# The high fp16 half of the gelu results made by ScalarE instead of VectorE, in a mixture-of-experts kernel

## The chip, the cores and the metric

The kernel runs on one core of a Trainium2 chip. The metric is the device time of one execution in microseconds (us), from the first to the last instruction and what lies around them. A core has five engines that run their own instruction streams and meet only at semaphores: TensorE (PE in the profile, its weight loads PEld), VectorE (DVE), ScalarE (ACT), GpSimd (POOL) and SyncE (SP, here only a queue that starts transfers).

## The reference

```python
x = L0_attn_x                                     # (8, 512, 256) fp32: 4096 tokens of 256
x = _layernorm(x + _L0_attn_ref(x, ...))          # scan over time, then a 256x256 projection
x = _layernorm(x + _L0_ffn_ref(x, ...))
...
# _L0_ffn_ref: 8 experts, each token goes to 2
logits = jnp.einsum('nc,ec->ne', xf, router_w)
top_w, top_i = jax.lax.top_k(jax.nn.softmax(logits, axis=-1), 2)
top_w = top_w / jnp.sum(top_w, axis=-1, keepdims=True)
h = jax.nn.gelu(jnp.einsum('nc,ech->enh', xf, w1), approximate=False)   # 256 -> 1024
y = jnp.einsum('enh,ehc->enc', h, w2)                                   # 1024 -> 256
out = jnp.einsum('ne,enc->nc', comb, y)
```

## The kernel before

**Two halves.** The first part (up to about 120 us of the profile) does the scan, the projection, the first layernorm and the routing. The second, which the change touches, is the expert part: tokens are sorted by expert into tiles of 256 rows (`SL`). There is room for 39 tiles (`NJ`); the profiled input uses 36. After the last tile comes the second layernorm.

**fp32 products out of fp16 halves.** Every operand of a matmul is split into a high fp16 part and a low one (what the high part left over), and three products stand for one: high by high, high by low, low by high. So the weights of each expert are split once, and the gelu results of each tile are split too.

**A tile j, engine by engine.** GpSimd starts two gathers of the tile's rows (`gather`, L455), SyncE transposes them by DMA (L370), TensorE does `up(j)` (48 matmuls, L583 to L585) into banks 0 to 3, one bank per quarter q. ScalarE's `gelu` (L717) reads bank q and writes `g[:, q, :]`, 128x512 fp32. VectorE's `split` writes `hh` (high, L951) and `hl` (low, L953). TensorE does `down(j)` (48 matmuls, L602 to L604). ScalarE's `copy_y` (L726) multiplies the result by the token's gate, out of PSUM into `ys`. GpSimd's `scatter` (L477, two instructions) adds `ys` to `acc_rows` in HBM; its `gather_w` (L465, two) fetches the gates.

**Who waits for what.** gelu(j) of quarter q waits for `up_done` and for `h_ready` of the same quarter of tile j-1 (`g` has one buffer). up(j) waits until all four gelus of tile j-1 are done. down(j) waits for `h_ready` and for copy_y(j-1). scatter(j) waits for copy_y(j). The buffers `hh`, `hl`, `xg`, `xgT`, `ys` and `wsl` have two places each.

**The order on each engine** is written out by `skewed`, a software pipeline: in step s an engine runs its stages for tile s minus a lag. TensorE runs up(s-1), down(s-2). ScalarE runs gelu(s), the weight splits of the step, copy_y(s-1). VectorE runs split(s-1), then its own weight splits. GpSimd runs gather(s), scatter(s-3), gather_w(s-1).

**The weight splits.** While the first seven tiles run, the weights of experts 1 to 7 are split as well, one expert per step: on ScalarE `split_high` (L695, two instructions of 128x2048) and on VectorE `split_low` (L913, two of 128x2048). They work in one chain: `split_low` of an expert waits for its `split_high`, and the next `split_high` waits for that `split_low`.

Of the kernel before, what the change touches and what calls it, by code (L numbers as in the profile page):

```python
# [26 lines left out]
ALU = mybir.AluOpType  # L27
ACT = mybir.ActivationFunctionType
# [8 lines left out]
def later(c, ring=2):  # L37

    return not isinstance(c, int) or c >= ring
# [36 lines left out]
def build(nc, x, a, b, w_out, b_out, router_w, w1, w2, out, xh_rows, xs_rows, acc_rows, w_rows):  # L76
    B, S, D = x.shape
    E, _, H = w1.shape
    N = B * S
    NT = N // P  # L80
# [27 lines left out]
    with ExitStack() as ctx:  # L108
        def sb(name, shape, dt):
            return ctx.enter_context(nc.sbuf_tensor(name, shape, dt))  # L110

        def sem(name):
            return ctx.enter_context(nc.semaphore(name))
# [4 lines left out]
        def carve(home, cursor, shape, dt=F32):  # L118
            words = 1
            for d in shape:  # L120
                words *= d
            words = words if dt in (F32, I32, U32) else words // 2
            v = home[:, cursor[0]:cursor[0] + words]
            cursor[0] += words
            assert cursor[0] <= home.shape[-1], (cursor, home.shape)
            v = v if dt == F32 else v.bitcast(dt)
            names = "abcd"[:len(shape)]
            return v.rearrange(f"p ({' '.join(names)}) -> p {' '.join(names)}", **dict(zip(names, shape)))
# [60 lines left out]
        g = carve(arena, at, [4, 512])  # L189
        hh = [carve(arena, at, [HC, SL], F16) for _ in range(2)]  # L190
# [28 lines left out]
        hs = sb("hs", [P, 1], F32)  # L219
# [76 lines left out]
        gelu_done = sem("gelu_done")  # L296
        hh_done = sem("hh_done")
        h_ready = sem("h_ready")
        down_done = sem("down_done")
# [22 lines left out]
        def flat(v):  # L322
            return v.rearrange("p a b -> p (a b)")
# [287 lines left out]
        def _(act):  # L611
# [61 lines left out]
            for dc in range(DC):  # L673
                last = act.activation(w_aug[:, dc, P:P + E], pool6[:, 5, dc * E:(dc + 1) * E], ACT.Copy,
                                      scale=ab[:, 1, dc:dc + 1])
# [36 lines left out]
            def gelu(j, u, half):  # L712
                for q in range(4):
                    act.wait_ge(up_done, 4 * j + q + 1)
                    if not isinstance(j, int) or j >= 1:
                        act.wait_ge(h_ready, 4 * (j - 1) + q + 1)
                    act.activation(g[:, q, :], bank[q][:, :], ACT.Gelu, scale=unz[:, 0:1]  # L717
                                   ).then_inc(gelu_done, 1)

            def copy_y(j, u, half):  # L720
                act.wait_ge(down_done, j + 1)
                act.wait_ge(wsl_loaded[u], 32 * (half + 1))
                if later(j):
                    act.wait_ge(y_added, 32 * (j - 1))
                for q in range(SUB):
                    act.activation(ys[u][:, q, :], bank[6 + q][:, 0:D], ACT.Copy, scale=wsl[u][:, q:q + 1]  # L726
                                   ).then_inc(ys_ready, 1)

            def split_highs(s):
                for m in range(2):  # L730
                    split_high(m, s + 1)

            act.wait_ge(route_ready, 1)
            skewed(act, NJ, [(0, gelu), (None, split_highs), (1, copy_y)], first=E - 1,
                   last=LAST, there=tiles_used(act))

# [24 lines left out]
        def _(dve):  # L761
# [182 lines left out]
            def split(j, u, half):  # L944
                if later(j):
                    dve.wait_ge(down_done, j - 1)
                for q in range(4):
                    hi = flat(hh[u][:, 2 * q:2 * q + 2, :])
                    lo = flat(hl[u][:, 2 * q:2 * q + 2, :])
                    dve.wait_ge(gelu_done, 4 * j + q + 1)  # L950
                    dve.tensor_scalar(hi, g[:, q, :], hs[:, 0:1], None, ALU.mult).then_inc(hh_done, 1)  # L951
                    dve.wait_ge(hh_done, 4 * j + q + 1)
                    dve.scalar_tensor_tensor(out=lo, in0=g[:, q, :], scalar=hs[:, 0:1], in1=hi,  # L953
                                             op0=ALU.mult, op1=ALU.subtract).then_inc(h_ready, 1)
# [5 lines left out]

            split_low(1, 0)
            skewed(dve, NJ, [(1, split), (None, split_lows)], first=E, last=LAST, there=tiles_used(dve))

            def f_statistics(c):
# [55 lines left out]
```

## Time and profile before

| | |
|---|---|
| time, median of 3 runs | 563.92 us (562.31 to 564.61) |
| the profiled execution: its time | 564.46 us |
| its span, first to last instruction | 562.6 us |
| mean granted TensorE clock | 0.915 |
| TensorE busy | 463.5 us (82%) |
| VectorE busy | 311.9 us (55%) |
| ScalarE busy | 243.4 us (43%) |
| GpSimd busy | 324.3 us (58%) |

The busy share is a mean over parts with different limits, so each part is read by itself. In a waits row, "A <- B: 166.5, 33, 11.9" says that A's engine sat idle for 166.5 us in total until B was done, 33 times, 11.9 us at most. In a timeline, a bracket behind a row holds the idle time ahead of the instruction and what ended it; x2 merges two instructions that follow one another, so that the duration runs from the start of the first to the end of the last. The names `arena` (the home of `g`, `hh`, `hl`, `ys`, `xg`, `xgT`), `wbuf` (the weights, in fp32 and split), `pool` (PSUM banks 2 to 7) and `bank` (PSUM banks 0 and 1) stand for several tensors.

### The profile page before, as it was taken

How to read it: one execution, taken by the hardware profiler on the slowest of the kernel's cores; microseconds unless marked ns; L12 is line 12 of the kernel's file. 1: busy time of each engine (PE TensorE's matmuls, PEld its weight loads, DVE VectorE, ACT ScalarE, POOL GpSimd, SP SyncE). 2: the span in 40 equal slices, each digit the busy share in tenths (PEclk: the TensorE clock that was granted, in tenths of full speed). 3: DMA queues.
4: the chain of work that ended last, by engine and by line, in shares of the span. 5: the costliest groups of instructions: out<-in, count | busy, mean ns of one | idle time of the engine just before them, and what ended most of it. 6: DMA issues, size and time to landing. Idle time of an engine off the chain costs nothing.

```text
span 562.6 us, 12353 instructions
## 1 busy us (share of the span) xinstructions
PE 463.5 (82%) x3861; PEld 412.7 (73%) x3862; DVE 311.9 (55%) x650; ACT 243.4 (43%) x376; POOL 324.3 (58%) x285
## 2 busy tenths in 40 slices
PE   5968765261999898999999999999999999999300
PEld 4957654151788787888888888888888888888200
DVE  2484676991799885453453453453553553553083
ACT  3546445961776573332432432332333433433064
POOL 4222344105258888777676777676676776773433
PEclk9999797555999999999999999999999999999755
DMA  8998832776223354453463453453453453451394
GB/s 305 358 382 284 319 146 92 269 275 86 58 37 52 75 80 69 77 89 60 73 93 57 75 93 65 74 85 65 76 83 68 75 82 73 67 88 22 47 396 193
DMA packets 75113, 71.21 MB, mean 127 GB/s; under 512 B 47624, under 2 KB 65552, under 8 KB 75024
## 3 DMA queue, kind: packets, MB, share of 16 engines
q1 hardware_dynamic: 54128, 38.84, 23.5%
q0 software_dynamic: 16128, 18.93, 21.8%
q10 hardware_dynamic: 4832, 13.12, 6.0%
q8 instruction: 14, 0.23, 0.2%
q14 instruction: 11, 0.09, 0.1%
HBM read 39.11 MB, written 26.51 MB: 117 GB/s over the span
## 4 chain that ended last, share of the span: by engine, by line
PE 62%; DVE 12%; ACT 7%; DMA 7%; issue 5%; POOL 4%; ACTq 1%; SPq 1%; POOLq 0%; DVEq 0%
PE pool L604 10%; PE pool L602 10%; PE pool L603 10%; PE bank L583 5%; PE bank L584 5%; PE bank L585 5%; PE pool L583 5%; PE pool L585 5%; PE pool L584 5%; DMA arena<-xh_rows,idx 2%; ACT wbuf L750 2%; ACT wbuf L616 2%; DVE arena L774 2%; DMA arena<-arena 2%; POOL acc_rows L477 2%
## 5 line engine op out<-in xcount | busy, mean ns | idle before, releaser
L477 POOL DMA_INDIRECT acc_rows<-arena,idx x72 | 120.4, 1672 | 79.6 <-ACT arena L726 60.9
L951 DVE TENSOR_SCALAR arena<-arena,hs 128x512 f16<-128x512 f32 x144 | 70.8, 492 | 169.5 <-ACT arena L717 166.5
L602 PE MATMUL pool<-wbuf,arena 128*128 x576 | 157.0, 273 | 1.1 <-issue 1.1
L603 PE MATMUL pool<-wbuf,arena 128*128 x576 | 157.0, 273 | 0.0
L604 PE MATMUL pool<-wbuf,arena 128*128 x576 | 157.0, 273 | 0.0
L953 DVE SCALAR_TENSOR_TENSOR arena<-arena,hs 128x512 f16<-128x512 f32 x144 | 108.3, 752 | 5.1
L455 POOL DMA_INDIRECT arena<-xh_rows,idx x72 | 74.0, 1028 | 47.5 <-issue 44.7
L465 POOL DMA_INDIRECT wsl<-w_rows,idx x72 | 84.0, 1167 | 23.6 <-issue 21.0
L583 PE MATMUL bank<-arena,wbuf 128*128 128x256 f16 x288 | 79.7, 277 | 21.6 <-DMA arena<-arena 20.7
L726 ACT ACTIVATE arena<-pool,wsl 128x256 f32<-128x256 f32 x72 | 30.2, 471 | 145.6 <-PE pool L604 145.6
L584 PE MATMUL bank<-arena,wbuf 128*128 128x256 f16 x288 | 79.7, 277 | 0.0
L585 PE MATMUL bank<-arena,wbuf 128*128 128x256 f16 x288 | 79.6, 276 | 0.0
L583 PE MATMUL pool<-arena,wbuf 128*128 128x256 f16 x288 | 78.5, 273 | 0.0
L584 PE MATMUL pool<-arena,wbuf 128*128 128x256 f16 x288 | 78.5, 273 | 0.0
L585 PE MATMUL pool<-arena,wbuf 128*128 128x256 f16 x288 | 78.5, 273 | 0.0
L717 ACT ACTIVATE arena<-bank,unz 128x512 f32<-128x512 f32 x72 | 49.4, 687 | 53.0 <-PE bank L585 53.0
L717 ACT ACTIVATE arena<-pool,unz 128x512 f32<-128x512 f32 x72 | 49.5, 687 | 43.7 <-PE pool L585 43.0
L602 PEld LDWEIGHTS pool<-wbuf,arena 128*128 128x128 f16 x576 | 56.4, 98 | 8.0 <-issue 1.4
L603 PEld LDWEIGHTS pool<-wbuf,arena 128*128 128x128 f16 x576 | 56.4, 98 | 6.6
L604 PEld LDWEIGHTS pool<-wbuf,arena 128*128 128x128 f16 x576 | 56.4, 98 | 6.5
L583 PEld LDWEIGHTS bank<-arena,wbuf 128*128 x288 | 28.5, 99 | 26.6 <-issue 23.0
L913 DVE SCALAR_TENSOR_TENSOR wbuf<-wbuf,ws 128x2048 f16<-128x2048 f32 x16 | 36.9, 2344 | 2.6 <-ACT wbuf L695 2.5
(155 smaller groups left out, 602.3 us busy)
## 6 DMA issues: line engine op xcount, KB each, us to landing
wbuf<-L_ffn_w SPq DMA_DIRECT2D x16, 1024.0 KB, 9.0
arena<-L_attn_x SPq DMA_DIRECT2D x8, 512.0 KB, 4.5
xh_rows<-wbuf ACTq DMA_DIRECT2D x8, 512.0 KB, 3.6
wbuf<-acc_rows ACTq DMA_DIRECT2D x8, 512.0 KB, 6.5
out<-wbuf SPq DMA_DIRECT2D x8, 512.0 KB, 2.6
xs_rows<-arena ACTq DMA_DIRECT2D x4, 512.0 KB, 4.4
xs_rows<-wbuf ACTq DMA_DIRECT2D x4, 512.0 KB, 4.8
arena<-xh_rows,idx POOLq DMA_INDIRECT x72
```

The lines of the kernel that those rows point to most:

```text
L455: nc.gpsimd.indirect_dma_start(out=xg[u][:, q, :], out_offset=None, in_=xh_rows, in_offset=column(0, j, q)).then_inc(xg_loaded[u], 16)
L465: nc.gpsimd.indirect_dma_start(out=wsl[u][:, q:q + 1], out_offset=None, in_=w_rows, in_offset=column(1, j, q)).then_inc(wsl_loaded[u], 16)
L477: nc.gpsimd.indirect_dma_start(out=acc_rows, out_offset=column(2, j, q), in_=ys[u][:, q, :], in_offset=None, compute_op=ALU.add).then_inc( ...
L583: pe.matmul(o, w_hi, x_hi, start=(dc == 0), stop=False)
L584: pe.matmul(o, w_hi, x_lo, start=False, stop=False)
L585: last = pe.matmul(o, w_lo, x_hi, start=False, stop=(dc == DC - 1))
L602: pe.matmul(o, hh[u][:, hc, c], w_hi, start=(hc == 0), stop=False)
L603: pe.matmul(o, hh[u][:, hc, c], w_lo, start=False, stop=False)
L604: last = pe.matmul(o, hl[u][:, hc, c], w_hi, start=False, stop=(hc == HC - 1))
L717: act.activation(g[:, q, :], bank[q][:, :], ACT.Gelu, scale=unz[:, 0:1]).then_inc(gelu_done, 1)
L951: dve.tensor_scalar(hi, g[:, q, :], hs[:, 0:1], None, ALU.mult).then_inc(hh_done, 1)
L953: dve.scalar_tensor_tensor(out=lo, in0=g[:, q, :], scalar=hs[:, 0:1], in1=hi, op0=ALU.mult, op1=ALU.subtract).then_inc(h_ready, 1)
```

## The change

The instruction of VectorE that scales a quarter of the gelu results by `hs` and rounds it to fp16 (`hi`, into `hh`) is taken out of `split`. ScalarE makes the same values by an activation `Copy` with the scale `hs`, straight behind the gelu of that quarter. It waits for that gelu (`gelu_done`), and in its first quarter also for down(j-2), since it writes over that tile's `hh`. VectorE keeps the low part, and now waits for ScalarE's `hh_done`. No transfer and no matmul is added, removed or moved.

```diff
--- before.py
+++ after.py
@@ -716,6 +716,11 @@
                         act.wait_ge(h_ready, 4 * (j - 1) + q + 1)
                     act.activation(g[:, q, :], bank[q][:, :], ACT.Gelu, scale=unz[:, 0:1]
                                    ).then_inc(gelu_done, 1)
+                    if q == 0 and later(j):
+                        act.wait_ge(down_done, j - 1)
+                    act.wait_ge(gelu_done, 4 * j + q + 1)
+                    act.activation(flat(hh[u][:, 2 * q:2 * q + 2, :]), g[:, q, :], ACT.Copy, scale=hs[:, 0:1]
+                                   ).then_inc(hh_done, 1)
 
             def copy_y(j, u, half):
                 act.wait_ge(down_done, j + 1)
@@ -947,8 +952,6 @@
                 for q in range(4):
                     hi = flat(hh[u][:, 2 * q:2 * q + 2, :])
                     lo = flat(hl[u][:, 2 * q:2 * q + 2, :])
-                    dve.wait_ge(gelu_done, 4 * j + q + 1)
-                    dve.tensor_scalar(hi, g[:, q, :], hs[:, 0:1], None, ALU.mult).then_inc(hh_done, 1)
                     dve.wait_ge(hh_done, 4 * j + q + 1)
                     dve.scalar_tensor_tensor(out=lo, in0=g[:, q, :], scalar=hs[:, 0:1], in1=hi,
                                              op0=ALU.mult, op1=ALU.subtract).then_inc(h_ready, 1)
```

On ScalarE, at the place where the weights of expert 1 have been split and tile 1 comes next: L695 is `split_high`, L717 the gelus, L726 `copy_y`, and the bracket names the semaphores that an instruction waits for. Before:

```order
L695 ACTIVATE wbuf1<-wbuf1,ws 128x2048 [waits w_ready]
L717 ACTIVATE arena<-bank0,unz 128x512 [waits h_ready,up_done]
L717 ACTIVATE arena<-bank1,unz 128x512 [waits h_ready,up_done]
L717 ACTIVATE arena<-pool6,unz 128x512 [waits h_ready,up_done] x2
L695 ACTIVATE wbuf0<-wbuf0,ws 128x2048 [waits w_ready]
L695 ACTIVATE wbuf1<-wbuf1,ws 128x2048 [waits w_ready]
L726 ACTIVATE arena<-pool6,wsl0 128x256 [waits wsl_loaded0,down_done]
```

With the change (L722 is the new instruction, and `copy_y` is now L731):

```order
L695 ACTIVATE wbuf1<-wbuf1,ws 128x2048 [waits w_ready]
L717 ACTIVATE arena<-bank0,unz 128x512 [waits h_ready,up_done]
L722 ACTIVATE arena<-arena,hs 128x512 [waits gelu_done]
L717 ACTIVATE arena<-bank1,unz 128x512 [waits h_ready,up_done]
L722 ACTIVATE arena<-arena,hs 128x512 [waits gelu_done]
L717 ACTIVATE arena<-pool6,unz 128x512 [waits h_ready,up_done]
L722 ACTIVATE arena<-arena,hs 128x512 [waits gelu_done]
L717 ACTIVATE arena<-pool6,unz 128x512 [waits h_ready,up_done]
L722 ACTIVATE arena<-arena,hs 128x512 [waits gelu_done]
L695 ACTIVATE wbuf0<-wbuf0,ws 128x2048 [waits w_ready]
L695 ACTIVATE wbuf1<-wbuf1,ws 128x2048 [waits w_ready]
L731 ACTIVATE arena<-pool6,wsl0 128x256 [waits wsl_loaded0,down_done]
```

Four new instructions stand between that weight split and the next, one behind each gelu, and so ahead of the copy of y of tile 0, whose first row is the last one here.

On VectorE, at the place between the results of tile 1 and those of tile 2: L913 is `split_low`, L951 and L953 are the high and the low part, and the bracket names the semaphores that an instruction waits for. Before:

```order
L953 SCALAR_TENSOR_TENSOR arena<-arena,hs 128x512 [waits hh_done]
L913 SCALAR_TENSOR_TENSOR wbuf0<-wbuf0,ws 128x2048 [waits whi_done]
L913 SCALAR_TENSOR_TENSOR wbuf1<-wbuf1,ws 128x2048 [waits whi_done]
L951 TENSOR_SCALAR arena<-arena,hs 128x512 [waits gelu_done,down_done]
L953 SCALAR_TENSOR_TENSOR arena<-arena,hs 128x512 [waits hh_done]
```

With the change (L918 is now `split_low`, L956 the low part; the first row is tile 1's):

```order
L956 SCALAR_TENSOR_TENSOR arena<-arena,hs 128x512 [waits hh_done] x4
L918 SCALAR_TENSOR_TENSOR wbuf0<-wbuf0,ws 128x2048 [waits whi_done]
L918 SCALAR_TENSOR_TENSOR wbuf1<-wbuf1,ws 128x2048 [waits whi_done]
L956 SCALAR_TENSOR_TENSOR arena<-arena,hs 128x512 [waits hh_done,down_done]
L956 SCALAR_TENSOR_TENSOR arena<-arena,hs 128x512 [waits hh_done] x3
```

The instructions for the high part are gone, the low parts follow one another and wait for ScalarE's copy, and the weight splits stand where they stood. The order of TensorE, GpSimd and SyncE is the same in both kernels.

## Rows read from the trace of the kernel before

**Rows 1.** The page: busy time of each engine; TensorE clock by slice.
```profile
PE 463.5 (82%) x3861; PEld 412.7 (73%) x3862; DVE 311.9 (55%) x650; ACT 243.4 (43%) x376; POOL 324.3 (58%) x285
...
PEclk9999797555999999999999999999999999999755
```

**Rows 2.** Chain of waits, whole kernel: total us, times, longest.
```profile
DVE arena L951 <- ACT arena L717: 166.5, 33, 11.9
...
PE bank L583 <- DMA arena<-arena: 20.7, 4, 16.3
```

**Rows 3.** Windows: length, then busy us of PE, PEld, DVE, ACT, POOL; PEclk.
```profile
188.00:198.00 10.00, 8.09 (x75) 7.01 (x73) 7.58 (x10) 4.81 (x8) 8.48 (x6) 1.00 0.39 66
...
218.00:228.00 10.00, 8.05 (x74) 6.97 (x73) 2.43 (x4) 2.21 (x4) 8.17 (x7) 1.00 0.53 92
...
300.00:400.00 100.00, 100.00 (x919) 89.64 (x917) 49.10 (x80) 35.05 (x58) 70.86 (x57) 1.00 0.46 77
```

**Rows 4.** Timeline of ScalarE, from the last gelu of tile 0: start us, us, instruction.
```profile
145.90 0.69 ACT L717 ACTIVATE arena<-pool,unz 128x512 f32<-128x512 f32 x1 [0.62 <-PE pool L585]
146.49 3.88 ACT L695 ACTIVATE wbuf<-wbuf,ws 128x2048 f16<-128x2048 f32 x2
150.27 1.25 ACT L717 ACTIVATE arena<-bank,unz 128x512 f32<-128x512 f32 x2
...
152.82 3.88 ACT L695 ACTIVATE wbuf<-wbuf,ws 128x2048 f16<-128x2048 f32 x2
157.48 0.84 ACT L726 ACTIVATE arena<-pool,wsl 128x256 f32<-128x256 f32 x2 [0.77 <-PE pool L604]
```

**Rows 5.** Timeline of ScalarE: an instruction, and one that waits for it.
```profile
116.74 0.19 ACT L616 ACTIVATION_READ_ACCUMULATOR wbuf<-wbuf 128x1 f32 x1
117.02 1.92 ACT L616 ACTIVATE wbuf<-wbuf 128x2048 bf16<-128x2048 f32 x1
```

**Rows 6.** Groups of ScalarE by form: total busy us, mean ns of one.
```profile
L695 ACT ACTIVATE wbuf<-wbuf,ws 128x2048 f16<-128x2048 f32 x16 | 31.2, 1991 | 4.1 <-DVE ws L862 4.1
...
L726 ACT ACTIVATE arena<-pool,wsl 128x256 f32<-128x256 f32 x72 | 30.2, 471 | 145.6 <-PE pool L604 145.6
L750 ACT ACTIVATE wbuf<-wbuf,shift,rstd 128x256 f32<-128x256 f32 x24 | 12.4, 584 | 0.0
...
L717 ACT ACT_TABLE_LOAD x1 | 1.3, 1283 | 0.0
```

**Rows 7.** Timeline of GpSimd, from the first scatter into the steady loop.
```profile
159.14 2.49 POOL L477 DMA_INDIRECT acc_rows<-arena,idx  x1 [13.80 <-ACT arena L726]
...
168.00 2.55 POOL L455 DMA_INDIRECT arena<-xh_rows,idx  x1 [0.30 <-issue]
170.85 2.81 POOL L477 DMA_INDIRECT acc_rows<-arena,idx  x1 [0.30 <-issue]
...
193.31 1.10 POOL L455 DMA_INDIRECT arena<-xh_rows,idx  x1 [0.30 <-issue]
...
216.47 0.97 POOL L455 DMA_INDIRECT arena<-xh_rows,idx  x1 [0.30 <-issue]
217.74 1.69 POOL L477 DMA_INDIRECT acc_rows<-arena,idx  x1 [0.30 <-issue]
...
248.15 1.63 POOL L477 DMA_INDIRECT acc_rows<-arena,idx  x1 [1.65 <-ACT arena L726]
...
256.11 0.94 POOL L455 DMA_INDIRECT arena<-xh_rows,idx  x1 [0.30 <-issue]
```

**Rows 8.** Timeline of VectorE: a pair of L913, and one L951.
```profile
167.39 4.60 DVE L913 SCALAR_TENSOR_TENSOR wbuf<-wbuf,ws 128x2048 f16<-128x2048 f32 x2
...
193.11 0.49 DVE L951 TENSOR_SCALAR arena<-arena,hs 128x512 f16<-128x512 f32 x1 [2.21 <-ACT arena L717]
```

**Rows 9.** The chain that ended last: its first y copy and the first matmul of tile 8.
```profile
157.85 0.48 ACT arena L726
...
225.19 0.28 PE bank L583
```

## The prediction

> **What bounds the kernel now.** I start with the page. TensorE is busy for 463.5 us, 82% of the span, and no other engine reaches 60% [rows 1]. So the first question is where TensorE waits inside the stage that the change touches, and for whom. The windows answer it in two halves. From 300 to 400 us TensorE is busy for 100.00 of 100 us, while VectorE is busy for 49.10 and ScalarE for 35.05 [rows 3]: in the steady loop nothing that these two do is on the path. The earlier windows look different: of the ten microseconds from 188 TensorE is busy for 8.09, and of those from 218 for 8.05 [rows 3]. The waits say what is missing there: TensorE waited for the transposed tile 20.7 us in four times, of which 16.3 were the very first one, so 4.4 us fell on three later tiles [rows 2], most of it in the two windows just named: tiles 5 and 8. The same list says that VectorE waited for the gelus 166.5 us in total: its queue has room nearly everywhere.
>
> Why is the transposed tile late? The chain of waits leads back from the first matmul of tile 8 (225.19 us) through the gathers and scatters of GpSimd to ScalarE's copy of the first y at 157.85 us [rows 9]. GpSimd cannot issue its first scatter before that copy, and it has its whole backlog behind it, gather of tile 4 included. The first scatter starts at 159.14, the sixth (tile 5) at 217.74 [rows 7]: 58.6 us for five steps, 11.7 each. In the steady loop a step of six indirect DMAs runs from 248.15 to 257.05, with its pause of 0.30 some 9.2 us, and then GpSimd waits for ScalarE [rows 7]. A tile of 96 matmuls takes TensorE 96 / 919 x 100 = 10.45 us [rows 3]. So between 159 and 218 us GpSimd is slower than TensorE and eats the lead of the gathers; after the last weight split it is faster. The excess of 58.6 - 5 x 9.2 = 12.6 us stands beside VectorE's weight splits. Two L913 ran from 167.39 to 171.99 [rows 8]; the gather that began under them at 168.00 took 2.55 us instead of 0.94, and the scatter at 170.85 took 2.81 instead of 1.63 [rows 7], both as if held until an L913 ended: 2.8 us for this pair. The pair that met the first scatter cost it 2.49 - 1.63 = 0.86. That leaves 11.7 us for five later pairs, 2.34 each.
>
> **The change part by part.**
>
> *VectorE loses 144 L951 of some 0.49 us*, 70.8 us of work. In the steady loop that buys nothing, since TensorE never waits for it. While weights are split VectorE becomes idle earlier; its lead is then given back to waiting for ScalarE.
>
> *ScalarE gains 144 copies of 128x512.* No row shows this form. The nearest is L695, the same operation with a scale from SBUF, four times as long: 1.99 us. A gelu of 512 elements takes 0.69 and a copy of 256 takes 0.47 [rows 4, 6], so 0.84 us per 1000 elements; 1.99 - 1.536 x 0.844 = 0.69 us. The upper bound is L750 (two pointers, 256 elements, 0.58) plus 0.22: 0.80; the lower is what queued activations take, 1.25 - 0.69 = 0.56 us from start to start [rows 4]. I take 0.69 alone and 0.57 until the next may start. It also has to wait for its own gelu: between an instruction's end at 116.93 and the start of one that waits for it at 117.02 lie 0.09 us [rows 5]. So a gelu with its copy costs 0.69 + 0.09 + 0.57 = 1.35 us where TensorE delivers a bank every 0.69 + 0.62 = 1.31 [rows 4]: level with it. No table is loaded for it: the one load ahead of the gelus (x1) serves the copies L695 and L726 among them too [rows 6].
>
> *In the steady loop this is hidden.* ScalarE's work per tile rises from 35.05 / 100 x 10.5 = 3.7 to about 6.0 us of 10.5. up(j+1) needs the gelus of tile j, which has all of down(j-1) as cover, 5.2 us; down(j) needs the low parts and has all of up(j+1), again 5.2 us. The chain from bank to low part grows from 0.69 + 0.49 + 0.75 to 0.69 + 0.09 + 0.69 + 0.75, 0.3 us more. Cost 0, and without that cover 0.3 us per tile. The wait for down(j-2) in the first quarter is met before up(j) starts: 0.
>
> *At the start it is not hidden.* Here the gelus of tile 1 run back to back, because ScalarE came late from the weight split: 150.27 to 152.82, 2.55 us for four [rows 4]. With the change:
> - tile 0: the fourth gelu stays within 0.04 us of 145.90; its copy comes 0.78 later and the weight split at 147.29 instead of 146.49: +0.80;
> - tile 1: four pairs take 5.40 instead of 2.55 us: +2.85, so the next weight split starts at 147.29 + 3.78 + 5.40 = 156.47 instead of 152.82;
> - the weight split itself, 3.78 from start to start: ScalarE is free for the copy of y at 160.2. Before, that copy waited for TensorE until 157.48, 0.9 us after ScalarE had come free. So it starts 2.75 us later.
>
> Queued behind this copy on ScalarE are the gelus of tile 2, then weight splits; TensorE has cover for both. But GpSimd's first scatter goes from 159.14 to about 161.9, and all later gathers with it. GpSimd has no pause from there to tile 8 in which to make it up: **+2.75 us**.
>
> *What comes back on GpSimd.* A gather that began 0.20 us into an L951 (193.11 to 193.60) took 1.10 instead of 0.94 [rows 7, 8], as if held until 193.6. That is 0.16 us a hit. Between none and a hit on every second of the 30 GpSimd instructions of five steps (15 x 0.16 = 2.4 us) I take three, since an L951 is short against the 1.9 us from one GpSimd instruction to the next: **-0.5 us**. The L913 pairs stay, five after the first scatter as before. They shift against GpSimd's instructions, and that is the large unknown: a pair costs 0.86 to 2.8 us by the rows above. If the average of five moves by 0.35, that is 1.75 us either way; I take 0.
>
> The "SBUF — State Buffer" page of the Trainium skill (Who interferes with whom) says that a `tensor_scalar` may enter a mode that shuts GpSimd out, while an instruction with two SBUF inputs contends only with GpSimd's reads, which it infers descriptor generation to be free of. By that rule the blocks come from L951, and their removal frees GpSimd. The trace differs: the 1.6 and 1.2 us of delay stand beside L913, which has two SBUF inputs.
>
> *The sum.* Each microsecond by which GpSimd is late at tile 8 is one for TensorE, which already waits there, and from tile 9 on GpSimd is the faster: 2.75 - 0.5 = +2.2 us. Against the profiled execution's own time that is 564.46 + 2.2 = 566.7; that execution lies 0.54 above the median of the runs shown, so I forecast a median of 563.92 + 2.2 = **566.1 us**. The stage from tile 9 to the end is unchanged.
>
> **The rivals.**
>
> *A, the forecast:* late y, late gathers, TensorE idle for 6 to 7 instead of 4.4 us. By the shift of pairs, +0.5 to +4: 564.4 to 567.9 us. Chance 0.50.
>
> *B, the delay is absorbed:* the first pair of L913 ends under the later scatter, and the later pairs meet fewer instructions, so GpSimd regains the 2.2 us: five pairs at 1.9 instead of 2.34. Within 0.7 of 563.9. Against it stands that GpSimd has no gap in this stretch. Chance 0.22.
>
> *C, faster:* what holds GpSimd goes away with L951. It decides from 2.75 us up: if the five steps of 11.7 fall below 11.15, the late start is repaid, and at the steady 9.2 all of TensorE's 4.4 us of waiting is: 559.5 us. For it speaks the held gather at 193.31; against it, that most of the 12.6 us lies beside L913. With a middle of 561.5, chance 0.12, of which 0.05 beyond 0.5%. The page's rule is this case.
>
> *D, ScalarE becomes the bound while weights are split:* its step is 5.40 + 3.78 + 0.84 = 10.0 us of 10.5. With 0.80 for the copy and 0.20 for the wait a pair costs 1.57 and the step 10.9: the y copies fall 0.4 us further behind in each of five steps, and the first one by 1.0 more. 2.2 + 1.0 + 2.0 = +5.2: 569.1 us. Chance 0.13.
>
> *E, the clock:* TensorE's granted clock stayed at full speed (1.00) in windows with 1.9 us of idle [rows 3], and on the page from the eleventh slice to the 37th [rows 1]; a pause of 3 us or more at tile 4 or 5 might send it to 1.2 GHz, where the same matmuls take twice as long. Some 3 us of matmuls at half speed, +3 on top of A: 569. Chance 0.03.
>
> **How the numbers follow.** The time is A's. The range must leave out no more than 0.2: below it, C's larger half; above it, D's far side. So 562.3 to 569.2 us; A alone 564.4 to 567.9. This kernel's runs lie within 0.4% of each other, so 0.5% (2.8 us: 561.1 and 566.7) is about what can be told from no change. Faster: C's 0.05. Slower: D and E (0.16) and the part of A above 566.7, 0.15: 0.31. Same: 0.64.
>
> **What the profile will show.** The new copies at 0.69 us and 1.35 us from gelu to gelu in tile 1; the second weight split at 156.5 and the first y copy at 160.2; the first scatter at 161.9; five steps of 11.5 us after it; tile 8's first matmul near 227.4, and from there to the end the same distances as before. TensorE's wait for the transposed tile rises from 20.7 to about 23 us. In the steady loop TensorE stays at 100%, ScalarE rises to some 57 of 100 us and VectorE falls to 28. I would be wrong if the copies took over 0.8 us, if a table load stood between gelu and copy, if the GpSimd steps came out far from 11.5, or if a y copy were not what the first scatter waits for.

## The result, and the profile after

| | before | with the change |
|---|---|---|
| median, 16 runs each | 564.48 us (562.31 to 565.46) | 566.75 us (564.94 to 568.96) |
| profiled execution: time, span | 564.46, 562.6 us | 566.43, 564.6 us |
| TensorE / VectorE / ScalarE / GpSimd busy | 463.5 / 311.9 / 243.4 / 324.3 us | 463.4 / 242.5 / 334.7 / 324.2 us |

The ratio of the two is 1.0043, with a 95% interval of 1.0029 to 1.0057. The changed kernel is slower, by 1.6 to 3.2 us.

The page of the changed kernel, first the busy time of the engines, then the granted TensorE clock over 40 slices, answers to [rows 1]:

```profile
PE 463.4 (82%) x3861; PEld 412.1 (73%) x3862; DVE 242.5 (43%) x506; ACT 334.7 (59%) x520; POOL 324.2 (57%) x285
...
PEclk9989797555999999999999999999999999999855
```

TensorE's work is the same. VectorE has lost 69 us and ScalarE has gained 91 us. Neither shows in the time by itself. The waits of the whole kernel answer to [rows 2] (total us, times, longest):

```profile
DVE arena L956 <- ACT arena L722: 240.0, 137, 13.3
...
PE bank L583 <- DMA arena<-arena: 22.9, 6, 16.8
```

TensorE waited for a transposed tile 22.9 us instead of 20.7. The first wait, for tile 0, was 16.8 instead of 16.3, so the later ones rose from 4.4 to 6.1 us, and they are five instead of three. The windows answer to [rows 3] (length, then the busy us of PE, PEld, DVE, ACT and POOL, then PE's clock, the DMA share and GB/s):

```profile
178.00:188.00 10.00, 7.50 (x68) 6.50 (x69) 7.02 (x6) 8.07 (x12) 8.48 (x6) 1.00 0.37 66
188.00:198.00 10.00, 9.59 (x89) 8.32 (x88) 7.05 (x6) 8.75 (x12) 8.48 (x6) 1.00 0.35 65
...
218.00:228.00 10.00, 8.27 (x77) 7.14 (x75) 2.34 (x4) 4.07 (x7) 8.10 (x7) 1.00 0.55 92
...
300.00:400.00 100.00, 100.00 (x918) 89.63 (x917) 28.55 (x38) 60.01 (x98) 69.61 (x57) 1.00 0.46 75
```

In the steady loop TensorE is still busy for 100.00 of 100 us, with ScalarE at 60.01 instead of 35.05 and VectorE at 28.55 instead of 49.10. The loss lies in the stage of the weight splits, where tile 4 now waits too (7.50 busy of ten from 178).

ScalarE's timeline, from the last gelu of tile 0 to the first y copy, answers to [rows 4]; L722 is the new copy and L731 the copy of y:

```profile
145.47 0.67 ACT L717 ACTIVATE arena<-pool,unz 128x512 f32<-128x512 f32 x1
146.18 0.72 ACT L722 ACTIVATE arena<-arena,hs 128x512 f16<-128x512 f32 x1
146.81 3.88 ACT L695 ACTIVATE wbuf<-wbuf,ws 128x2048 f16<-128x2048 f32 x2
150.59 0.67 ACT L717 ACTIVATE arena<-bank,unz 128x512 f32<-128x512 f32 x1
151.29 0.72 ACT L722 ACTIVATE arena<-arena,hs 128x512 f16<-128x512 f32 x1
151.92 0.67 ACT L717 ACTIVATE arena<-bank,unz 128x512 f32<-128x512 f32 x1
...
155.91 3.88 ACT L695 ACTIVATE wbuf<-wbuf,ws 128x2048 f16<-128x2048 f32 x2
159.69 0.81 ACT L731 ACTIVATE arena<-pool,wsl 128x256 f32<-128x256 f32 x2
```

The second weight split starts at 155.91 instead of 152.82, and the y copy runs straight behind it, at 159.69 instead of 157.48. The form of the new instruction (total busy us, mean ns of one, idle before):

```profile
L722 ACT ACTIVATE arena<-arena,hs 128x512 f16<-128x512 f32 x144 | 103.9, 722 | 6.7
```

GpSimd's timeline answers to [rows 7]:

```profile
161.33 2.72 POOL L477 DMA_INDIRECT acc_rows<-arena,idx  x1 [15.48 <-ACT arena L731]
...
169.16 1.86 POOL L455 DMA_INDIRECT arena<-xh_rows,idx  x1 [0.30 <-issue]
...
219.23 1.69 POOL L477 DMA_INDIRECT acc_rows<-arena,idx  x1 [0.30 <-issue]
```

Its first scatter starts at 161.33 instead of 159.14, its sixth at 219.23 instead of 217.74. A pair of weight splits on VectorE (now L918), which answers to [rows 8], stands beside the gather of 169.16 that took 1.86 us:

```profile
167.81 4.64 DVE L918 SCALAR_TENSOR_TENSOR wbuf<-wbuf,ws 128x2048 f16<-128x2048 f32 x2 [1.14 <-ACT wbuf L695]
```

And the first matmul of tile 8 in the chain that ended last, which answers to [rows 9]:

```profile
226.67 0.28 PE bank L583
```

It starts 1.48 us later than before (225.19). Absolute times of two profiles have to be compared with care: the parts ahead of the tiles are the same in both kernels and do not take the same time in each execution. The first matmul of tile 0, before and after:

```profile
138.03 0.39 PE L583 MATMUL bank<-arena,wbuf 128*128 128x256 f16 x1 [16.26 <-DMA arena<-arena]
```

```profile
138.30 0.39 PE L583 MATMUL bank<-arena,wbuf 128*128 128x256 f16 x1 [16.83 <-DMA arena<-arena]
```

So 0.27 of the 1.48 us was there before any tile ran.

### The profile page after: what moved, and what is told of

It reads as the page before. It is cut to its first block, busy times and chain, and to the rows that moved or that the text cites. A ratio compares the mean times of both kernels' runs of the same rounds, so it can differ in the third digit from the quotient of the medians.

```text
span 564.6 us, 12387 instructions
## 1 busy us (share of the span) xinstructions
PE 463.4 (82%) x3861; PEld 412.1 (73%) x3862; DVE 242.5 (43%) x506; ACT 334.7 (59%) x520; POOL 324.2 (57%) x285
## 4 chain that ended last, share of the span: by engine, by line
PE 55%; DVE 13%; ACT 10%; POOL 8%; issue 6%; DMA 5%; ACTq 1%; SPq 0%; POOLq 0%; DVEq 0%
PE pool L602 9%; PE pool L603 9%; PE pool L604 9%; PE bank L583 5%; PE bank L585 5%; PE bank L584 5%; PE pool L584 4%; PE pool L583 4%; PE pool L585 4%; POOL acc_rows L477 3%; POOL arena L455 3%; POOL wsl L465 2%; ACT wbuf L616 2%; DVE arena L779 2%; ACT wbuf L755 2%
## 5 line engine op out<-in xcount | busy, mean ns | idle before, releaser
L956 DVE SCALAR_TENSOR_TENSOR arena<-arena,hs 128x512 f16<-128x512 f32 x144 | 108.0, 751 | 240.1 <-ACT arena L722 240.0
L477 POOL DMA_INDIRECT acc_rows<-arena,idx x72 | 117.7, 1634 | 81.2 <-ACT arena L731 62.3
L722 ACT ACTIVATE arena<-arena,hs 128x512 f16<-128x512 f32 x144 | 103.9, 722 | 6.7
L455 POOL DMA_INDIRECT arena<-xh_rows,idx x72 | 76.5, 1062 | 47.7 <-issue 45.3
L583 PE MATMUL bank<-arena,wbuf 128*128 128x256 f16 x288 | 79.4, 276 | 23.8 <-DMA arena<-arena 22.9
L731 ACT ACTIVATE arena<-pool,wsl 128x256 f32<-128x256 f32 x72 | 30.1, 469 | 115.4 <-PE pool L604 115.4
L717 ACT ACTIVATE arena<-bank,unz 128x512 f32<-128x512 f32 x72 | 48.8, 678 | 30.5 <-PE bank L585 30.5
L717 ACT ACTIVATE arena<-pool,unz 128x512 f32<-128x512 f32 x72 | 48.2, 669 | 0.0
L918 DVE SCALAR_TENSOR_TENSOR wbuf<-wbuf,ws 128x2048 f16<-128x2048 f32 x16 | 37.0, 2349 | 8.7 <-ACT wbuf L695 7.5
```

The costliest lines, as they stand in the source:

```text
L455: nc.gpsimd.indirect_dma_start(out=xg[u][:, q, :], out_offset=None, in_=xh_rows, in_offset=column(0, j, q)).then_inc(xg_loaded[u], 16)
L477: nc.gpsimd.indirect_dma_start(out=acc_rows, out_offset=column(2, j, q), in_=ys[u][:, q, :], in_offset=None, compute_op=ALU.add).then_inc( ...
L583: pe.matmul(o, w_hi, x_hi, start=(dc == 0), stop=False)
L722: act.activation(flat(hh[u][:, 2 * q:2 * q + 2, :]), g[:, q, :], ACT.Copy, scale=hs[:, 0:1]).then_inc(hh_done, 1)
```

## The experiments

Each ratio is against the kernel before, run beside it on the same chip. In the excerpts of code, `...` stands for lines left out. "First scatter" and "sixth scatter" are where GpSimd starts them; before, 159.14 and 217.74 us [rows 7].

**1. Which tiles cost the time: the first two alone.** The changed kernel with VectorE making the high part of tiles 0 and 1, and ScalarE that of all others (the semaphore `hh_own` keeps the two makers apart):

```diff
 # ScalarE, behind each gelu
+                    if later(j):          # tile 2 and on
...
                         act.activation(flat(hh[u][:, 2 * q:2 * q + 2, :]), g[:, q, :], ACT.Copy, scale=hs[:, 0:1]
                                        ).then_inc(hh_done, 1)
 # VectorE
...
+                    else:                 # tiles 0 and 1
+                        dve.wait_ge(gelu_done, 4 * j + q + 1)
+                        dve.tensor_scalar(hi, g[:, q, :], hs[:, 0:1], None, ALU.mult).then_inc(hh_own, 1)
+                        dve.wait_ge(hh_own, 4 * j + q + 1)
```

> The changed kernel, but VectorE makes the high part of tiles 0 and 1 as before; ScalarE makes it from tile 2 on, so 136 of the 144 copies stay. Theory 1 (the cost is the late first y copy, which starts GpSimd's chain late): the first y copy is back near 157.5 us, the first scatter near 159.1, and the time is that of the kernel before, ratio 1.000 (0.998 to 1.002). Theory 2 (ScalarE's added work costs something in each tile while weights are split): six of eight such tiles still pay, ratio about 1.003. Theory 3 (the shift of the weight splits against GpSimd's instructions decides): anything from 0.997 to 1.004, with the sum of GpSimd's five steps after the first scatter telling it.

Measured: 563.33 us, ratio 0.9993 (0.9978 to 1.0007). The loss is gone with 8 of the 144 copies. The mirror image, the kernel before with ScalarE making the high part of tiles 0 and 1 only:

```diff
 # ScalarE, behind each gelu
+                    if not later(j):      # tiles 0 and 1
+                        act.wait_ge(gelu_done, 4 * j + q + 1)
+                        act.activation(flat(hh[u][:, 2 * q:2 * q + 2, :]), g[:, q, :], ACT.Copy, scale=hs[:, 0:1]
+                                       ).then_inc(hh_done, 1)
...
```

> The kernel before, but ScalarE makes the high part of tiles 0 and 1 only: 8 of the 144 copies. Theory 1 (late first y copy): the whole loss of the change, ratio about 1.004, with the first scatter near 161.3 us. Theory 2 (each tile pays): a quarter of it or less, ratio 1.001. Theory 3 (shift of pairs): GpSimd's five steps after the first scatter come out other than 57.9 to 58.6 us, and the time with them.

Measured: 566.11 us, ratio 1.0051 (1.0033 to 1.0069). Eight copies cost what 144 do, within the intervals. The profiled execution of this kernel was its slowest, at 569.46 us; a part of the reason stands with rival E below. GpSimd's first and sixth scatter, first with ScalarE's copies from tile 2 on:

```profile
158.69 2.49 POOL L478 DMA_INDIRECT acc_rows<-arena,idx  x1 [13.96 <-ACT arena L733]
...
216.97 1.63 POOL L478 DMA_INDIRECT acc_rows<-arena,idx  x1 [0.30 <-issue]
```

and with ScalarE's copies for tiles 0 and 1 only:

```profile
161.45 2.88 POOL L478 DMA_INDIRECT acc_rows<-arena,idx  x1 [17.07 <-ACT arena L731]
...
220.29 1.68 POOL L478 DMA_INDIRECT acc_rows<-arena,idx  x1 [0.30 <-issue]
```

The start of the chain is set by tiles 0 and 1. Theory 2, a cost in each tile (all three theories stand in the expectations), falls.

**2. The late y copy by itself.** Tiles 0 and 1 also hold gelus and weight splits back, so the next kernel delays the y copy and nothing ahead of it: the kernel before, with the first y copy repeated four times.

```diff
+                if isinstance(j, int) and j == 0:
+                    for k in range(4):
+                        act.activation(ys[u][:, 0, :], bank[6][:, 0:D], ACT.Copy, scale=wsl[u][:, 0:1]
+                                       ).then_inc(y_again, 1)
+                        act.wait_ge(y_again, k + 1)
                 for q in range(SUB):
```

> The kernel before, with the first y copy of tile 0 repeated four more times ahead of it, each waiting for the one before: it is done some 2.2 us later and nothing else is added (the values are the same). Theory 1: GpSimd's first scatter starts 2.2 us later (161.3) and the time rises by 1.5 to 2.5 us, ratio 1.003 to 1.0045. Theory 2: the work on ScalarE in the other tiles is as before, so no change, ratio 1.000. Theory 3: GpSimd's chain absorbs or doubles the delay, depending on which instruction meets which weight split.

Measured: 566.36 us, ratio 1.0046 (1.0027 to 1.0065). ScalarE's timeline shows the four repeats (L728) and then the y copy itself (L732), 1.98 us later than before:

```profile
157.43 2.00 ACT L728 ACTIVATE arena<-pool,wsl 128x256 f32<-128x256 f32 x4 [0.77 <-PE pool L605]
159.46 0.84 ACT L732 ACTIVATE arena<-pool,wsl 128x256 f32<-128x256 f32 x2
```

GpSimd's first and sixth scatter in the same kernel:

```profile
161.12 2.89 POOL L478 DMA_INDIRECT acc_rows<-arena,idx  x1 [16.00 <-ACT arena L732]
...
220.01 1.69 POOL L478 DMA_INDIRECT acc_rows<-arena,idx  x1 [0.30 <-issue]
```

2.0 us of delay on one instruction of ScalarE, with nothing else added, give a loss as large as the change's. With eight repeats:

> The kernel before with the first y copy repeated eight more times, so that it is done some 4.2 us later. Theory 1: GpSimd has no pause up to tile 8, so the loss grows with the delay: 3.5 to 4.5 us, ratio 1.006 to 1.008. Theory 3 (the shift of the weight splits against GpSimd's instructions decides, not the delay): the loss does not double; the five steps of GpSimd after the first scatter differ from the 58 us of the other kernels by more than 1 us. The added copies also hold ScalarE's gelus of tile 2, which have TensorE's other half of a tile as cover.

Measured: 567.76 us, ratio 1.0054 (1.0032 to 1.0077), first and sixth scatter:

```profile
163.51 1.85 POOL L478 DMA_INDIRECT acc_rows<-arena,idx  x1 [18.03 <-ACT arena L732]
...
221.22 1.69 POOL L478 DMA_INDIRECT acc_rows<-arena,idx  x1 [0.30 <-issue]
```

The first scatter is 4.37 us late and the sixth only 3.48. By the medians the loss is 3.6 us against the 564.17 of the kernel before beside it, where the single delay lost 2.7 against 563.65. The loss grows, but less than twofold, and the two intervals overlap. So the expected doubling is not shown; theory 3 has a part in it, since GpSimd's five steps vary between 57.7 and 58.9 us over these kernels.

The profiles show how the parts add up. Each is counted from its own first matmul of tile 0; "five steps" is from the first to the sixth scatter, and the last column adds up the two differences against the kernel before:

| kernel | first matmul | to the first scatter | five steps | to the last y copy | the two differences |
|---|---|---|---|---|---|
| before | 138.03 | 21.11 | 58.60 | 387.34 | |
| changed | 138.30 | 23.03 | 57.90 | 388.53 (+1.19) | +1.22 |
| ScalarE from tile 2 on | 137.36 | 21.33 | 58.28 | 387.27 (-0.07) | -0.10 |
| ScalarE for tiles 0 and 1 | 137.20 | 24.25 | 58.84 | 392.36 (+5.02) | +3.38 |
| y copy repeated four times | 137.77 | 23.35 | 58.89 | 389.85 (+2.51) | +2.53 |
| y copy repeated eight times | 138.12 | 25.39 | 57.71 | 390.77 (+3.43) | +3.39 |

In four of the five other kernels the lateness of GpSimd's first scatter and the change of its five steps give the whole difference of the tile stage, to 0.04 us. In the fifth another 1.64 us comes from the clock (rival E below).

**3. Taking the lateness of GpSimd away.** The changed kernel with the scatter one step later in GpSimd's order, so that the gather of tile 4 no longer stands behind the first scatter:

```diff
-            skewed(pool, NJ, [(0, gather), (3, scatter), (1, gather_w)], first=NJ - LAST, last=LAST, there=tiles)
+            skewed(pool, NJ, [(0, gather), (4, scatter), (1, gather_w)], first=NJ - LAST, last=LAST, there=tiles)
```

> The changed kernel, with the scatter on GpSimd one step later in its order (lag 4 instead of 3), so that the gather of tile 4 stands ahead of the first scatter and every gather has one tile more of lead. Theory 1 (all that TensorE waits for in this stage, 4.4 us before and some 6 after, is GpSimd's lateness): TensorE's wait for transposed tiles shrinks to the first one, and the time falls to about 561 us, ratio 0.993 against the kernel before. Theory 2 (ScalarE itself holds TensorE): the loss of 2.3 us stays and only the old 4.4 go, ratio 0.996. It could also lose: a later scatter makes y wait for its buffer, or lengthens the end by one scatter.

Measured: 559.55 us, ratio 0.9920 (0.9893 to 0.9948). TensorE's waits for a transposed tile in this kernel:

```profile
PE bank L583 <- DMA arena<-arena: 15.3, 1, 15.3
```

Only the wait of tile 0 is left. The same edit on the kernel before:

> The kernel before with the scatter one step later in GpSimd's order. Theory 1 (the change costs time only through GpSimd's lateness): without that lateness the change is free, so this kernel and the changed one with the same order (559.6 us, ratio 0.992) come out alike, 0.990 to 0.994. Theory 2 (ScalarE's copies cost something of their own): this one is faster than the other by about 2 us, ratio 0.988.

Measured: 559.39 us, ratio 0.9923 (0.9897 to 0.9950), with these waits:

```profile
PE bank L583 <- DMA arena<-arena: 17.2, 2, 16.0
```

With gathers ahead, the two kernels come out alike, and each ratio is known to some 0.3%, 1.5 us. So beyond GpSimd's lateness no cost of the change is seen, nor a gain from what it frees on VectorE. Inside they are not alike. In the kernel before TensorE still waits at tile 8:

```profile
219.36 0.28 PE L583 MATMUL bank<-arena,wbuf 128*128 128x256 f16 x1 [1.25 <-DMA arena<-arena]
```

and five steps of GpSimd take 57.1 us there (first scatter 164.00, sixth 221.07), but 49.7 in the changed kernel (167.20 and 216.92). The number of weight splits is the same; how they fall against GpSimd's instructions is not. In the kernel before this scatter began 0.58 us into a pair and took 3.26 us:

```profile
174.62 3.26 POOL L477 DMA_INDIRECT acc_rows<-arena,idx  x1 [0.30 <-issue]
```

```profile
174.04 4.61 DVE L913 SCALAR_TENSOR_TENSOR wbuf<-wbuf,ws 128x2048 f16<-128x2048 f32 x2
```

In the changed kernel the scatter began 0.01 us ahead of its pair and took 1.62 us:

```profile
177.09 1.62 POOL L477 DMA_INDIRECT acc_rows<-arena,idx  x1 [0.30 <-issue]
```

```profile
177.10 4.62 DVE L918 SCALAR_TENSOR_TENSOR wbuf<-wbuf,ws 128x2048 f16<-128x2048 f32 x2 [1.14 <-ACT wbuf L695]
```

Ten GpSimd instructions of the five steps began under a weight split in either kernel. They took 11.7 us beyond their usual time in the one and 4.2 us in the other. (Undisturbed, the six instructions of a step take 1.63 and 1.59 us for the scatters, 1.02 and 0.98 for the gates, 0.95 and 0.94 for the gathers.) Whether the better fall is the change's doing or chance, one profile of each does not show.

**4. What makes GpSimd slow: VectorE's weight splits.** The kernel before without the low part of the weights from expert 1 on (VectorE writes 32 columns of it instead of 2048, and TensorE's third product uses the high part in its place):

```diff
-                        w_lo = w16(0, e, WE + dc * H + hc * P, P)
+                        w_lo = w_hi
...
-                dve.scalar_tensor_tensor(out=w16(m, e, WE, WE), in0=wbuf[m][:, e + 1, :], scalar=ws[:, m:m + 1],
-                                         in1=w16(m, e, 0, WE), op0=ALU.mult, op1=ALU.subtract
+                n = WE if e == 0 else 32
+                dve.scalar_tensor_tensor(out=w16(m, e, WE, n), in0=wbuf[m][:, e + 1, 0:n], scalar=ws[:, m:m + 1],
+                                         in1=w16(m, e, 0, n), op0=ALU.mult, op1=ALU.subtract
                                          ).then_inc(w_ready, 1)
```

> The kernel before without the low part of the weights from expert 1 on: VectorE's split writes 32 columns of it instead of 2048, and TensorE's third product uses the high part in its place, so that it does as many matmuls. If VectorE's long L913 hold GpSimd (the reading in the prediction): GpSimd's steps after the first scatter fall from 11.7 to about 9.3 us, TensorE's 4.4 us of waiting shrink to under 1, ratio 0.992 to 0.994. If instead only a tensor_scalar in a two-port mode can hold it, as the Trainium skill's SBUF page has it: the steps stay at 11 us or more, since all 144 L951 are still there, and the time stays.

Measured: 558.45 us, ratio 0.9903 (0.9878 to 0.9929). The starts of GpSimd's first three scatters:

```profile
156.74 1.64 POOL L477 DMA_INDIRECT acc_rows<-arena,idx  x1 [13.83 <-ACT arena L726]
...
167.17 1.63 POOL L477 DMA_INDIRECT acc_rows<-arena,idx  x1 [1.51 <-ACT arena L726]
...
177.65 1.63 POOL L477 DMA_INDIRECT acc_rows<-arena,idx  x1 [1.51 <-ACT arena L726]
```

A step takes some 10.5 us, TensorE's pace, and GpSimd now waits 1.51 us in it for the y copy. The ratio is lower than expected (0.992 to 0.994). The 144 L951 are all there, so the slowness was not theirs. By absolute time the first scatter starts 2.40 us earlier than before, but tile 0's first matmul does too (135.59 instead of 138.03). The next kernel asks whether the number of SBUF inputs matters. It has an instruction of the same size with one input, so it leaves the low part out as well:

```diff
+                if e >= 1:
+                    dve.tensor_scalar(w16(m, e, WE, WE), wbuf[m][:, e + 1, :], ws[:, m:m + 1], None, ALU.mult
+                                      ).then_inc(w_ready, 1)
+                    return
```

> The kernel before, with VectorE's weight split from expert 1 on replaced by a tensor_scalar of the same 128x2048, fp32 to fp16, that reads one SBUF tensor instead of two (it writes the high part again in place of the low one, so the low part is left out of the computation). If a single-input instruction in a two-port mode holds GpSimd, as the Trainium skill's SBUF page has it and as the one hit beside an L951 suggests, the GpSimd instruction that begins under it is stretched until it ends, but it is about half as long (1.2 us instead of 2.34): steps of some 10 us, ratio 0.991 to 0.996. If only instructions with two SBUF inputs hold GpSimd, no instruction is stretched and its busy time per step is that without any weight split, 9.2 us, ratio 0.991.

Measured: 559.31 us, ratio 0.9915 (0.9887 to 0.9944). The instruction takes 1.29 us, from 163.06 to 164.35, on VectorE:

```profile
163.06 1.29 DVE L914 TENSOR_SCALAR wbuf<-wbuf,ws 128x2048 f16<-128x2048 f32 x1 [0.61 <-ACT wbuf L695]
```

and on GpSimd the instruction that began ahead of it kept its time, while the gather that began 0.56 us into it took 1.55 instead of 0.94:

```profile
162.34 0.97 POOL L465 DMA_INDIRECT wsl<-w_rows,idx  x1 [0.30 <-issue]
163.62 1.55 POOL L455 DMA_INDIRECT arena<-xh_rows,idx  x1 [0.30 <-issue]
```

So both kinds hold a GpSimd instruction that begins under them until they end, and what counts is how much of them is left at that moment, at most their length. The last single remedy follows from that: the changed kernel with each of VectorE's weight splits from expert 1 on in four pieces, with the same values.

```diff
-                dve.scalar_tensor_tensor(out=w16(m, e, WE, WE), in0=wbuf[m][:, e + 1, :], scalar=ws[:, m:m + 1],
-                                         in1=w16(m, e, 0, WE), op0=ALU.mult, op1=ALU.subtract
-                                         ).then_inc(w_ready, 1)
+                n = 4 if e >= 1 else 1
+                for k in range(n):
+                    o, w = k * (WE // n), WE // n
+                    last = dve.scalar_tensor_tensor(out=w16(m, e, WE + o, w), in0=wbuf[m][:, e + 1, o:o + w],
+                                                    scalar=ws[:, m:m + 1], in1=w16(m, e, o, w),
+                                                    op0=ALU.mult, op1=ALU.subtract)
+                last.then_inc(w_ready, 1)
```

> The changed kernel with each of VectorE's weight splits from expert 1 on cut into four instructions of 512 columns (56 instead of 14, some 0.7 us more work per expert pair of 4.6 us, and the same values). If an L913 holds GpSimd until it ends, a piece holds it for at most 0.75 us instead of 2.3: GpSimd's steps fall from 11.6 to 10.5 us or less and the time by 2 to 5 us, ratio 0.995 to 1.000. If the hold goes with the total work of VectorE and not with the length of an instruction, the steps stay at 11.6 or grow and the time stays at 1.004.

Measured: 559.38 us, ratio 0.9916 (0.9891 to 0.9942). GpSimd's first and eleventh scatter instructions (the first of tile 0 and the first of tile 5):

```profile
161.39 2.17 POOL L477 DMA_INDIRECT acc_rows<-arena,idx  x1 [16.11 <-ACT arena L731]
...
211.46 2.20 POOL L477 DMA_INDIRECT acc_rows<-arena,idx  x1 [1.14 <-ACT arena L731]
```

The first scatter is as late as in the changed kernel (161.39), but the five steps take 50.1 us instead of 57.9, and TensorE waits only 0.1 us for a transposed tile after the first. The late start costs next to nothing. The ratio is lower than the 0.995 to 1.000 expected.

**5. Both remedies together**, in the changed kernel:

> The changed kernel with both remedies, the scatter one step later and the weight splits in pieces of 512 columns. With the scatter alone TensorE no longer waits for a transposed tile after the first, and with the pieces alone it does so once for 0.1 us: if the lateness of GpSimd was all, both together give nothing more than either, ratio 0.990 to 0.994. If something else of the weight splits still costs TensorE time, it comes out lower, under 0.990.

Measured: 558.48 us, ratio 0.9895 (0.9865 to 0.9924), the lowest ratio of all. Its interval overlaps those of either remedy alone, so that both give more than one is not shown. All these versions, with one remedy or both, beat the kernel before and the changed one.

## Why the prediction was right

The forecast was a median of 566.1 us, +2.2, and the chance of "the same within 0.5%" was the largest. Measured were 566.75 us and a ratio of 1.0043, which is +2.4 us on 564.48. The path was the forecast one: a late y copy, a late first scatter, late gathers, TensorE waiting. That the size fits to 0.2 us is in part luck, as the steps show:

- **The price of the copy.** Predicted 0.69 us, measured 0.722. The wait for its own gelu was 0.03 us (141.08 + 0.69 to 141.80) instead of 0.09. The pair of gelu and copy takes 1.33 us (150.59 to 151.92), predicted 1.35. No table load came between.
- **Tile 0** was to put the weight split 0.80 us back; it went back 0.32. Counted from its own fourth gelu it went back by 1.34 - 0.59 = 0.75; that gelu itself came earlier (145.47 instead of 145.90). In the window from 142 to 143 us TensorE's granted clock was 1.00 after and 0.50 before: it rose sooner in this execution, which the change does not explain. So part of the lateness that was forecast did not appear here for a reason that has nothing to do with the change.
- **Tile 1.** Four pairs take 155.91 - 150.59 = 5.32 us, predicted 5.40, and the y copy waits for ScalarE itself: +2.21 instead of +2.75. Experiment 2 shows that this copy alone is enough.
- **GpSimd** starts 2.19 us later and takes 57.9 us for five steps instead of 58.6. The -0.5 taken for the missing L951 came out as -0.7, but not through them. In the kernel before, seven of the 30 GpSimd instructions of the five steps began under an L951, and took 0.45 us beyond their usual time in all. Nine began under another short instruction and lost 0.73, and twelve under a weight split and lost 12.75 (the prediction had put 12.6 on the weight splits). With the change seven began under an L956 and lost 1.08, and twelve under a weight split and lost 12.14. So short instructions cost 1.18 us before and 1.08 after. The other 0.6 comes from how the pairs fell, the term that the prediction left at 0 and called the large unknown. The term fits by luck.
- **Tile 8** starts 1.48 us later, predicted 2.2, and 0.27 of that was there at tile 0. The last y copy keeps it (525.37 before, 526.83 after, +1.46). The remaining 0.5 us of the 2.0 by which the spans differ arise behind it, where the last scatters land (the load behind them starts at 532.97 and 534.99); the change touches nothing there. In the twelve profiled kernels the stretch from the end of the last expert matmul to the end of the span takes between 37.3 (the kernel before) and 38.5 us, so 0.5 us is within what it varies by. The median shift of 2.3 is thus larger than the 1.2 us that the profiled pair shows inside the tile stage. How much of it varies from run to run stays open; 1.2 lies outside the interval of 1.6 to 3.2.
- **The steady loop** costs nothing, as experiment 1 shows with 136 copies in it: 0.9993.

Of the rivals, **B (absorbed)** did not come: GpSimd regained 0.7 us of its 2.2, by the shift of the pairs that B names. In experiment 3 such a shift was worth 7.5 us, so B was possible. **C (faster)** is refuted in its mechanism: what holds GpSimd is not L951 but the long weight splits. The Trainium skill's "SBUF — State Buffer" page (Who interferes with whom) says that a `tensor_scalar` can enter a mode in which it shuts GpSimd out; experiment 4 shows such a hold, though not the mode. The page's inference that an instruction with two SBUF inputs leaves descriptor generation alone does not hold here: the gather at 168.00 took 2.55 us beside one [rows 7]. **D** did not come: the pair stayed at 1.33 us, and ScalarE's step took 9.89 us (from the weight split at 155.91 to the next at 165.80), less than TensorE's 10.45. **E**, a drop of the clock, was given a chance of 0.03 and is real, though not in this profile. TensorE's pause ahead of tile 4 was 2.55 us in the changed kernel:

```profile
180.50 0.28 PE L583 MATMUL bank<-arena,wbuf 128*128 128x256 f16 x1 [2.55 <-DMA arena<-arena]
```

and its granted clock stayed at 1.00, in windows as above:

```profile
178.00:180.00 2.00, 0.00 (x0) 0.00 (x0) 2.00 (x2) 2.00 (x3) 1.70 (x2) 1.00 0.77 124
180.00:182.00 2.00, 1.50 (x14) 1.27 (x15) 2.00 (x2) 0.28 (x1) 1.70 (x2) 1.00 0.05 8
```

With the y copy repeated four times the pause was 2.90 us:

```profile
181.26 0.39 PE L584 MATMUL bank<-arena,wbuf 128*128 128x256 f16 x1 [2.90 <-DMA arena<-arena]
```

and the clock went to 0.50, 1.2 instead of 2.4 GHz, for some 3.4 us:

```profile
178.00:180.00 2.00, 0.35 (x4) 0.07 (x1) 2.00 (x2) 0.84 (x2) 1.45 (x2) 1.00 0.85 132
180.00:182.00 2.00, 0.74 (x4) 0.56 (x5) 1.00 (x1) 0.00 (x0) 1.84 (x1) 0.69 0.09 10
182.00:184.00 2.00, 2.00 (x11) 1.34 (x10) 0.00 (x0) 0.00 (x0) 1.55 (x2) 0.50 0.12 27
```

The profiles with ScalarE's copies in tiles 0 and 1 only (pause 3.32 us, half clock for 3.4 us) and with eight repeats (3.41 us, half clock for 6.8 us) show such a drop too. At tile 4 it cost nothing in the end. The first matmul of tile 8 stands 7.45 and 7.44 us behind the sixth scatter in the kernel before and the changed one, and 7.44, 7.29 and 7.51 us in the three kernels with the drop: TensorE had caught up with GpSimd and waited for it again at tile 8, for 1.96, 1.80 and 1.50 us. The profile with ScalarE's copies in tiles 0 and 1 has a second drop, right behind tile 8's pause of 1.96 us:

```profile
227.73 0.28 PE L584 MATMUL bank<-arena,wbuf 128*128 128x256 f16 x1 [1.96 <-DMA arena<-arena]
```

```profile
228.00:230.00 2.00, 2.00 (x15) 1.53 (x13) 0.00 (x0) 0.12 (x1) 1.51 (x2) 0.63 0.32 90
230.00:232.00 2.00, 2.00 (x11) 1.45 (x10) 1.24 (x2) 0.57 (x1) 1.70 (x2) 0.51 0.33 51
```

Behind tile 8 no wait for GpSimd is left to absorb it. From tile 8's first matmul to the last y copy it took 301.83 us (227.73 to 529.56), where the kernel before took 300.18 and the changed one 300.16. So this drop cost 1.65 us, about half of what rival E had taken. How many of the 16 runs of the changed kernel had a drop is not known. Its two slowest, 568.73 and 568.96 us, have the lowest mean granted clock (0.908, the others 0.909 to 0.917), which fits a drop but does not show one.

## What to carry to other kernels

An engine at 43% busy is not idle where it matters: before work is moved to it, its timeline is read in the stage where it runs back to back, and one asks who waits for what stands behind the new instructions. Here that was an engine that issues transfers in order, with no pause in which to make up a late start for 60 us. And when an engine that issues transfers is late, look at the order in its own queue and at the length of the vector instructions beside it: one number in the order, or the same work in four pieces, gave 4 to 5 us against the kernel before, while moving 70 us of work off a half-idle engine gave nothing.

## What the runs showed of the hardware

- An indirect DMA instruction of GpSimd that began under a VectorE instruction was held until that one ended. This holds for one with two SBUF inputs (2.34 us long) and for a `tensor_scalar` (1.29 us). A gather then took some 0.82 us more (to 170.55 beside 169.73, to 165.17 beside 164.35), a scatter some 1.5 (161.33 + 2.72 = 164.05 beside 162.54, the end of the pair that began at 157.93). One that began ahead of the VectorE instruction kept its time (0.97 beside a split that began 0.72 us later, 1.62 beside a pair that began 0.01 us later), and so did one that began 0.03 us behind it (the gather at 166.74 in the kernel before, 0.95 us, under an L953 that began at 166.71).
- An instruction of 128x512 that waits for the one before it on ScalarE started 0.03 us after that one's end (150.59 + 0.67 to 151.29).
- Pauses of TensorE of 2.90, 3.32 and 3.41 us were followed by 3.4 to 6.8 us at half clock, and so was one of 1.96. One of 2.55 us was not, nor those of 1.91 and 1.95 in the kernel before. So the length of the pause alone did not decide it. A drop of 3.4 us cost 1.65 us where nothing behind it was waiting.
